# FFN1 in seven products: sums that accumulate in PSUM, four VectorE sums a quad, and two classical quads

### What is the reference?

```python
# attention
sq = elu_plus_one(x @ Wq.T + bq);  sk = elu_plus_one(x @ Wk.T + bk);  v = x @ Wv.T + bv
kv = einsum('bhsd,bhse->bhde', sk, v)
attn = einsum('bhsd,bhde->bhse', sq, kv) / (einsum('bhsd,bhd->bhs', sq, sk.sum(2))[..., None] + 1e-6)
x1 = layernorm(x + attn @ Wo.T)
# feed-forward, w1 (8192, 2048), w2 (2048, 8192)
def absmean_quant(w):
    scale = mean(abs(w))
    return sign(w) * (abs(w) >= scale * 0.7)
h = gelu(einsum('bsd,fd->bsf', x1, absmean_quant(w1)) + b1)        # FFN1
out = layernorm(x1 + einsum('bsf,df->bsd', h, absmean_quant(w2)) + b2)  # FFN2
```

### What was edited?

- `NU_CL` is 2: quads 2 and 3 are computed with seven products too. 62 quads take the Strassen form. `tern_w1(4)` and `tern_w1(5)` are no longer made ahead of the loop but in quads 2 and 3 of it; GpSimd's weight sums begin with j = 1.
- Banks are fixed: M4, M2 and M6 share bank P of a quad's parity, M5 and M3 bank Q, M1 and M7 bank R; two sets of three, and bank 7 for the threshold.
- M2, M3, M6 and M7 no longer start a bank afresh (`start` only for M1, M4, M5): they add to what lies there. M2 adds to M4; M3 adds to M5; M7 adds to V, which VectorE wrote into M1's bank; M6 adds to what VectorE wrote into M2's bank.
- VectorE makes four sums: QD = copy(M4) - M5 (to SBUF), QV = M1 + QD (to PSUM), QE = M3 + copy(V) (to SBUF), QF = QE - M2 (to PSUM). ScalarE copies twice (M4, V) instead of three times. GELU reads PSUM.
- The order on TensorE is M4, M5 of quad u, then M7 and M6 of quad u-1 (`late_products`), then M1, M2, M3 of quad u.
- Waits of loads and of FFN2's start name M6 of a quad where they named M3; FFN2's banks are swapped.

The core of the diff:

```diff
-NU_CL = 4
+NU_CL = 2
-F2_BANK = [[4, 5, 6, 7], [0, 1, 2, 3]]
+F2_BANK = [[0, 1, 2, 3], [4, 5, 6, 7]]
...
             if i == Q5:
                 e.wait_ge(v_w1, 2 * j + 1)
-                if j >= 4:
-                    e.wait_ge(t_m, n_m(2 * (j - 2) + 1, M3))
+                if j >= 3:
+                    e.wait_ge(t_m, n_m(2 * (j - 2) + 1, M6))
...
-        for i in (Q5, Q1, Q6, Q7, Q2):
-            sum_block(2, i)
+        for i in (Q5, Q1, Q2, Q7, Q6):
+            sum_block(1, i)
...
+        def late_products(u):
+            if P == 0:
+                e.wait_ge(p_q, n_qs(j, Q7))
+            e.wait_ge(a_c, n_c(u, CV))
+            product(u, M7, w_sum(j, 3), xsum(P, 2))
+            if P == 0:
+                e.wait_ge(p_q, n_qs(j, Q6))
+            if u < NU_CL + 2:
+                e.wait_ge(p_bs, P + 1)
+            e.wait_ge(v_q, n_q(u, QF))
+            product(u, M6, w_sum(j, 2), xsum(P, 1))
+        for u in range(NU_CL, NU):
+            if u < NU_CL + 2:
+                e.wait_ge(v_bs, 4 + 2 * P + 2)
+                e.wait_ge(a_h, 4 * (u - 1))
+            else:
+                e.wait_ge(a_h, n_h(u - 2, H22))
+            if P == 0:
+                e.wait_ge(v_w1, 2 * j + 2)
+            product(u, M4, w_half_block(2 * j + 1, 1), xblk(P, 1, 0))
+            if P == 0:
+                e.wait_ge(p_q, n_qs(j, Q5))
+            product(u, M5, w_sum(j, 0), xblk(P, 1, 1))
+            if u > NU_CL:
+                late_products(u - 1)
+            if P == 0:
+                e.wait_ge(p_q, n_qs(j, Q1))
+            product(u, M1, w_sum(j, 1), xsum(P, 0))
+            if P == 0:
+                e.wait_ge(p_q, n_qs(j, Q2))
+            e.wait_ge(a_c, n_c(u, CT))
+            product(u, M2, w_sum(j, 4), xblk(P, 0, 0))
+            e.wait_ge(v_q, n_q(u, QD))
+            product(u, M3, w_half_block(2 * j, 0), xblk(P, 0, 1))
+        late_products(NU - 1)
...
-        tern_w1(4)
-        tern_w1(5)
         e.wait_ge(v_bs, 4)
         for P in range(2):
-            e.wait_ge(t_cl, 12 + 4 * P)
+            e.wait_ge(t_cl, 4 + 4 * P)
             e.wait_ge(p_bs, P + 1)
...
+        def late_sums(u):
+            e.wait_ge(t_m, n_m(u, M3))
+            e.wait_ge(a_c, n_c(u, CV))
+            e.tensor_tensor(tmp_v(u), PB[m_bank(u, M3)], tmp_v(u), ALU.add).then_inc(v_q)
+            e.wait_ge(v_q, n_q(u, QE))
+            e.wait_ge(a_h, n_h(u, H21))
+            e.tensor_tensor(PB[m_bank(u, M6)], tmp_v(u), PB[m_bank(u, M2)], ALU.subtract).then_inc(v_q)
...
+            if u > NU_CL:
+                late_sums(u - 1)
+            e.tensor_tensor(tmp_d(u), tmp_d(u), PB[m_bank(u, M5)], ALU.subtract).then_inc(v_q)
             if j + 1 < 32:
                 tern_w1(2 * (j + 1) + P)
+            e.tensor_tensor(PB[m_bank(u, M7)], PB[m_bank(u, M1)], tmp_d(u), ALU.add).then_inc(v_q)
```

More of the change, by code:

```diff
@@ L338, in build_nc @@
     p_id, p_b2, p_bs, p_q = [sem(n) for n in ("p_id", "p_b2", "p_bs", "p_q")]
-    M1, M4, M5, M6, M7, M2, M3 = range(1, 8)
+    M1, M2, M3, M4, M5, M6, M7 = range(1, 8)
     def n_m(u, i):
-        return 7 * (u - NU_CL) + i
-    C1, C4, C5 = 1, 2, 3
+        d = u - NU_CL
+        if i in (M4, M5):
+            return 7 * d - 1 + (i == M5) if d else 1 + (i == M5)
+        if i in (M7, M6):
+            return 7 * d + (8 if u < NU - 1 else 6) + (i == M6)
+        return 7 * d + 3 + (M1, M2, M3).index(i)
+    CT, CV = 1, 2
     def n_c(u, i):
-        return 3 * (u - NU_CL) + i
-    VF1, VF2, VH1, VF, VC21, VH2, VC12, VC22 = range(1, 9)
+        return 2 * (u - NU_CL) + i
+    QD, QV, QE, QF = range(1, 5)
     def n_q(u, i):
-        return 8 * (u - NU_CL) + i
-    HF, H21, H12, H22 = range(1, 5)
+        return 4 * (u - NU_CL) + i
+    H21, H12, H11, H22 = range(1, 5)
     def n_h(u, i):
@@ L362, in n_hs @@
         return 16 * (j + 1)
-    Q5, Q1, Q6, Q7, Q2 = range(1, 6)
+    Q5, Q1, Q2, Q7, Q6 = range(1, 6)
     def n_qs(j, i):
         return 5 * (j - NU_CL // 2) + i
+    P_BANK, Q_BANK, R_BANK = [0, 4], [1, 5], [2, 6]
+    THR2_BANK = 7
     def m_bank(u, i):
-        return (n_m(u, i) - 1) % 8
-    THR2_BANK = m_bank(THR2_QUAD, M7)
+        return {M4: P_BANK, M2: P_BANK, M6: P_BANK, M5: Q_BANK, M3: Q_BANK,
+                M1: R_BANK, M7: R_BANK}[i][u % 2]
     N_THR = [0, 5, 11]
@@ L610, in gpsimd_program @@
             if j + 1 < 32:
-                for i in (Q5,) if P == 0 else (Q1, Q6, Q7, Q2):
+                for i in (Q5,) if P == 0 else (Q1, Q2, Q7, Q6):
                     sum_block(j + 1, i)
@@ L826, in product @@
                 ins = e.matmul(PB[m_bank(u, i)], w[:, dc * 128:(dc + 1) * 128], x[:, dc * 512:(dc + 1) * 512],
-                               start=(dc == 0), stop=(dc == 7))
+                               start=(dc == 0 and i in (M1, M4, M5)), stop=(dc == 7), skip_group_check=True)
             ins.then_inc(t_m)
-        for u in range(NU_CL, NU):
+        def late_products(u):
             j, P = u // 2, u % 2
-            first = u == NU_CL
             if P == 0:
-                e.wait_ge(p_q, n_qs(j, Q1))
-            if u < NU_CL + 2:
-                e.wait_ge(v_bs, 2 * P + 2)
-            if first:
-                e.wait_ge(a_h, 12)
-            elif u >= NU_CL + 2:
-                e.wait_ge(v_q, n_q(u - 2, VC22))
-            product(u, M1, w_sum(j, 1), xsum(P, 0))
-            if u < NU_CL + 2:
-                e.wait_ge(v_bs, 4 + 2 * P + 2)
-            if not first:
-                e.wait_ge(a_c, n_c(u - 1, C1))
-                e.wait_ge(v_q, n_q(u - 1, VF2))
-            product(u, M4, w_half_block(2 * j + 1, 1), xblk(P, 1, 0))
-            if u == THR2_QUAD:
-                e.wait_ge(v_q, n_q(u - 1, VH1))
-                threshold(1, THR2_BANK)
-            if not first:
-                e.wait_ge(a_c, n_c(u - 1, C4))
-            product(u, M5, w_sum(j, 0), xblk(P, 1, 1))
+                e.wait_ge(p_q, n_qs(j, Q7))
+            e.wait_ge(a_c, n_c(u, CV))
+            product(u, M7, w_sum(j, 3), xsum(P, 2))
             if P == 0:
```

134 lines of the change are left out of this document (54 added, 80 removed).

### What did one profiled run look like?

One profiled execution on the slowest core, in us unless ns is written; L12 is line 12 of the kernel. 1 busy time (PEld: TensorE's weight loads), 2 busy tenths in 40 slices (PEclk: granted clock), 3 DMA queues, 4 the chain that ended last, 5 costly groups with the idle time before them and its releaser, 6 DMA issues.

```text
span 2430.7 us, 31986 instructions; the slowest of 8 cores (2420.1 to 2430.7 us)
## 1 busy us (share of the span) xinstructions
PE 2384.4 (98%) x11300; PEld 1090.7 (45%) x11300; DVE 1250.4 (51%) x1401; ACT 724.6 (30%) x1109; POOL 559.7 (23%) x418
## 2 busy tenths in 40 slices
...
GB/s 167 201 221 210 201 206 191 154 246 239 271 228 189 269 265 262 263 256 263 201 148 165 145 167 185 320 278 286 267 170 281 172 261 252 207 85 55 87 204 116
DMA packets 107100, 507.55 MB, mean 209 GB/s; under 512 B 12992, under 2 KB 12992, under 8 KB 69952
## 3 DMA queue, kind: packets, MB, share of 16 engines
...
## 4 chain that ended last, share of the span: by engine, by line
PE 89%; DMA 6%; DVE 2%; POOL 1%; issue 1%; ACT 0%; DVEq 0%; POOLq 0%; ACTq 0%; SPq 0%
PE PB L915 30%; PE PB L826 29%; PE PB L753 9%; PE PB L929 5%; PE PB L790 4%; PE PB L727 3%; PE PB L720 3%; PE PB L686 2%; PE PB L817 2%; DMA MC<-w2h 2%; DMA x1s<-R 2%; DMA RW<-wvh 1%; DMA R<-xres 1%; POOL R L578 1%; PE PB L742 1%
## 5 line engine op out<-in xcount | busy, mean ns | idle before, releaser
L915 PE MATMUL PB<-R 128*128 128x512 fp8e4 x2576 | 559.7, 380 | 6.6 <-DVE R L1051 6.6
L826 PE MATMUL PB<-R,RW 128*128 128x512 bf16 x2400 | 537.7, 379 | 0.2 <-issue 0.2
L915 PEld LDWEIGHTS PB<-R 128*128 128x128 bf16 x2576 | 252.7, 98 | 312.3 <-issue 10.0
L826 PEld LDWEIGHTS PB<-R,RW 128*128 128x128 fp8e4 x2400 | 234.8, 98 | 283.3 <-issue 0.6
L604 POOL TENSOR_TENSOR RW<-MC 128x1024 fp8e4<-128x1024 fp8e4 x120 | 246.0, 2082 | 280.8 <-DVE MC L1051 280.8
L1186 DVE TENSOR_TENSOR MC<-PB,MC 128x512 f32<-128x512 f32 x56 | 38.3, 684 | 411.3 <-PE PB L915 226.6
L753 PE MATMUL PB<-R,MB 128*128 128x512 bf16 x1024 | 231.1, 379 | 0.0
L826 PE MATMUL PB<-R,MC 128*128 128x512 bf16 x960 | 226.8, 379 | 0.1
L915 PE MATMUL PB<-R,RW 128*128 128x512 fp8e4 x784 | 170.4, 379 | 0.0
L1051 DVE SCALAR_TENSOR_TENSOR MC<-MA,thr,MB 128x2048 fp8e4<-128x2048 f32 x64 | 159.8, 2498 | 6.7
L753 PEld LDWEIGHTS PB<-R,MB 128*128 128x128 bf16 x1024 | 100.1, 98 | 120.7
...
...
...
## 6 DMA issues: line engine op xcount, KB each, us to landing
...
```

The source lines that it names most:

```text
L826: ins = e.matmul(PB[m_bank(u, i)], w[:, dc * 128:(dc + 1) * 128], x[:, dc * 512:(dc + 1) * 512], start=(dc == 0), stop=(dc == 7))
L915: ins = e.matmul(PB[F2_BANK[P][cc]], hid(fc, P)[:, cc * 128:(cc + 1) * 128], w2q_sb(s, g, q)[:, j * 512:(j + 1) * 512], start=(fc == 0), s ...
```

### How long did it take before?

| | us |
|---|---|
| median of 3 runs | 2703.05 |
| lowest to highest of them | 2431.68 to 2717.67 |
| span of the profiled execution, slowest core (7) | 2430.7 |
| spans of its eight cores | 2420.1 to 2430.7 |

### What was predicted before the run?

The prediction took TensorE to bound the kernel, never waiting in the Strassen quads. Its terms, 2430.7 - 3.5 + 16.0 + 0.5 + 0.5 + 0.5, gave a span of 2444.7 us, said as 2446, range 2435 to 2459.

### Did it help?

The kernel now needs 0.61% more time.

The changed kernel took 2445.0, 2445.0 and 2447.0 us, the kernel before 2431.1, 2431.3 and 2431.7; the ratio is 1.0061, with a 95% interval of 1.0047 to 1.0074. So the change costs 14 to 15 us, and 2446 were foretold.

What follows compares the result with a forecast made beforehand.

Steps and rivals of the forecast that it cites:

- the two of +0.5 behind the start: Where Strassen quads begin: TensorE's clock slowing after a wait, and late abs_half loads delaying ScalarE; +0.5 us each.
- Matmuls, -3.5: Quads 2 and 3 on TensorE go from 64 to 56 matmuls each: 16 x 0.216 = -3.5 us.
- The start, +16.0: Quad 2's M4, M5, M1, M2 wait for VectorE's and GpSimd's preparations: +2.9, +8.2, +2.4, +2.5 us.
- The lower end of the term, 11.1: Start of the Strassen quads if VectorE and GpSimd share without loss: last two waits go, 11.1 instead of 16.0 us.
- The prediction's first rival: Start covered after all: x1 store some 8 us earlier or GpSimd's sums quicker; 2431.6 or 2429 us; chance 0.08.
- The clock, +0.5: TensorE's clock falls after the 8.2 us wait at quad 2's M5; +0.5 us, 4 if M1 to M3 are slow.
- ScalarE's late loads, +0.5: Quad 3's abs_half loads come late and ScalarE's copy of V queues behind: +0.5 us, up to 6.
- A steady quad, 0: In steady quads TensorE never waits for the new sums; tightest step has 3.6 us of slack; 0 us.
- FFN2's start, +0.5: Where FFN2 begins: QF before M6 +0.1, last GELU +0.4, w2 tile wait left at 6.6, +-2; sum +0.5 us.
- the second: Rival: TensorE waits in every quad, each microsecond beyond 3.6 paid 62 times; chance 0.06, half over 2% (2480 and more).
- the third: Rival: the loads behind the start of the Strassen quads, or FFN2's, are late; 2457 to 2468 us; chance 0.09.

Runs made afterwards that it cites:

- the last run: The changed kernel's scheme with four classical quads, plus eleven instead of seven ternary w2 tiles made in FFN1: 0.9967 of the kernel before, 2424.9 us.

### Where the prediction was right, and where it failed

**The step that failed: from the time to "same".** The prediction's sum has a loss of 14 us, 0.6%, and its layout for that loss held. But then it says that differences under 2% are about what a measurement of this kernel tells from no change, and on that ground gives "same" a chance of 0.96 and "slower" one of 0.03. The measurement is finer than that. The times compared lie within 0.6 us of each other before and within 2.0 after, 13 us apart, and the interval of the ratio, 1.0047 to 1.0074, leaves no room for "no change". The kernel is slower, by what the sum had said. The prediction names no run for its 2%; the runs tell 0.6% from no change.

**The terms that failed: the two of +0.5 behind the start.** For the clock and for ScalarE's late loads together 1.0 us was added and up to 10 held ready. On the slowest core both measured 0: the clock fell, but inside waits that were there anyway, and no load was late enough. The details are below. That the time still came out within 1 us of the forecast is in part luck, since other parts moved by as much.

**What bounds the kernel: right.** VectorE has 147.6 us less to do and nothing came of it; TensorE's windows read 50.00 of 50 before and after.

**Matmuls, -3.5: right.** 16 fewer, and the stretch that holds them is longer only by the start's term.

**The start, +16.0: right in size, and on this core in each step.** From a product's start less the one before it, less 1.73: M4 774.65 against 771.4 due, 3.3 late (2.9 foretold); M5 784.18, 7.8 more (8.2); M1 2.3 more (2.4); M2 2.4 more (2.5). The sum is 15.7. The store landed at 772.4, 8.9 us after its issue (9.6 in the earlier trace rows). `xsum(1,1)` waited for the running subtraction, as foretold, and the two engines took turns. The lower end of the term, 11.1, which supposed that they share, is excluded by the 4.00 and 4.08 us rows.

The other cores show how firm this is. On six of them the same four steps sum to 15.4 to 17.3 us; the longest are where the store took 11.7 and 12.2 us to land. On core 2 it landed after 7.6 us, `xsum(1,1)` got ahead of the second subtraction, and that one took 10.02 us instead of 2.29. There M4 waited 10.8 us and M5 not at all:

```profile
PE PB L840 <- DVE R L1145: 10.8, 1, 10.8
```

The sum is 16.0 there too: who goes first moves the wait from one product to another, not its size. The prediction's first rival, a store that lands earlier, is thereby weakened; 2 us earlier than in the earlier trace rows gained nothing.

**The clock, +0.5: the moment wrong, the cost 0.** The prediction had the clock fall in the 8.2 us wait. It fell during M4, behind the 3.12 us wait, as the windows of TensorE show (granted clock third from last), 0.50 being the 1.2 GHz level:

```profile
774.00:776.00 2.00, 1.35 (x7) 0.67 (x8) 0.28 (x1) 2.00 (x5) 2.00 (x1) 0.99 0.63 229
776.00:778.00 2.00, 0.96 (x3) 0.05 (x1) 0.00 (x0) 0.70 (x3) 2.00 (x1) 0.50 0.93 265
...
790.00:792.00 2.00, 0.77 (x4) 0.15 (x2) 2.00 (x3) 0.00 (x0) 2.00 (x1) 1.00 0.00 0
```

M4 took 2.31, M5 3.57 and M1 2.58 instead of 1.89, but the next product had to wait for GpSimd after each of them (7.22, 0.44 and 1.54 us), so the slow matmuls lay inside time that was lost anyway. The 4 us that were held ready for it did not come, though M5 and M1 were slow.

**ScalarE's late loads, +0.5: not on the slowest core.** TensorE has no such wait on core 5; on cores 0 and 7 it waited 0.7 and 0.6 us for a GELU. The same mechanism cost 1.8 us with four classical quads, 0.25 with `xsum(1,1)` on VectorE and 1.3 in the last run: it is there, and its size hangs on when the loads land.

**A steady quad, 0: right; a term of the slack was off.** A sum whose result goes to PSUM takes 0.69 to 0.70 us, the lower bound that was given. But QF follows QE by 0.86 us, not by the 0.61 of the earlier trace rows: QF waits for QE's own result, and 0.17 of idleness is shown ahead of it. QF ends at 1003.12, 3.3 us ahead of M6 (due at 1002.95 + 3.46), where 3.6 were said. In odd `tern_w2` quads 0.4 is left where 0.2 was said, and the first half of `tern_w2` took 1.78, as the layout's wait for GpSimd's running sum has it (9.6 to 11.4).

**FFN2's start, +0.5: right within what the cores differ by.** QF before M6 cost 0.15 (0.1 foretold), the last GELU 0.28 (0.4), the last w2 tile 6.30 (6.6 left as it was). Not in the sum were 0.2 for a hidden tile and 0.7 because the 16 matmuls behind the wait took 6.37 us instead of 5.66. From FFN2's start on, core 5 is thus 1.3 us longer than core 7 was, where the sum had 0.4. But such a difference is also found between two cores of one execution: before the change the 16 matmuls took 4.9 to 6.3 us on the other cores. The means of the eight cores differ by 0.5.

**The sum.** Foretold +14.0 of span, measured +12.7. 0.6 of the difference lies ahead of quad 1, in what the change does not touch; the clock's and the loads' 1.0 did not come; the start was 0.3 smaller; core 7's own middle stretch before was 0.3 longer than the 767.1 of cores 1 to 5; FFN2 took 0.9 more. That leaves less than 0.1. Of the rivals the first and the second did not come; the third is there as a mechanism, in sizes of 0 to 2 us, not of 11. Its "2457 to 2468" was wrongly added as well: the upper ends beside it are 14 us, which on 2446 is 2460.
